# Layer 1's attention in fixed lags of tasks with its routing inside, and the experts' stores on GpSimd's queue

## The chip, the core and the metric

One core of a Trainium2 chip runs the whole kernel, a network of four layers. The metric is the device time of one execution in microseconds, the median of the runs shown.

## What is computed

The input is 32 sequences of 64 tokens with 256 features; `ctx_1024` has as many context rows of 128 features. Each layer adds a gated cross-attention and a gated mixture of eight experts, two per token:

```python
x = x + jnp.tanh(g_xattn[l]) * attention_l(_layernorm(x), ctx_1024, ...)
x = x + jnp.tanh(g_ffn[l]) * experts_l(_layernorm(x), ...)
```

Layer 1's attention, with 16 heads of 128 and norms on queries and keys:

```python
q = rmsnorm((hidden_states @ Wq).reshape(B, Sq, H, D), gq)
k = rmsnorm((encoder_hidden_states @ Wk).reshape(B, Skv, H, D), gk)
v = (encoder_hidden_states @ Wv).reshape(B, Skv, H, D)
scores = jnp.einsum('bqhd,bkhd->bhqk', q, k) * scale
out = jnp.einsum('bhqk,bkhd->bqhd', jax.nn.softmax(scores, axis=-1), v)
return out.reshape(B, Sq, H * D) @ Wo
```

Its experts have 176 hidden units; layer 0's have 128 and layer 2's 256. For each token the two largest of eight router logits choose the experts, and a softmax over the two gives their weights. Layer 3's experts, 16 units each, are computed densely, for every token.

## The kernel before

The 2048 tokens are 16 tiles of 128 rows, a tile being two sequences of 64. `x` stays in SBUF throughout. All matrix products are in float32. The engines run in blocks, one per stage; inside a block each engine has an order of its own, written out by hand, and semaphores join them.

**Layer 1's attention** (`normed_attention`, from L992). A prologue (`absorb_part`) first multiplies each head's value weights into its output weights, so the raw context rows serve as values. For a tile TensorE turns the normalised rows and the context (`turn_x`), makes eight products of 512 columns, four for queries and four for keys, alternately into two banks (`project`, L1028), turns each after its norm (`turn`, L1039), makes the scores of eight heads at a time as 32 products of 64 rows and 64 columns (`score`, L1048), turns the probabilities (`turn_probs`, L1055), multiplies them with the context rows (`values`, L1067) and sums over the heads (`sum_heads`, L1078). ScalarE squares each product (L1143), VectorE sums the squares per head (L1214), GpSimd adds epsilon and raises to the power -1/2 (L1200, L1202), VectorE applies the norm (L1221). The softmax has its maxima and subtraction on VectorE (`shift`) and one exponential per eight heads on ScalarE. `c_even` holds the context rows of the tile's two sequences in its first 64 rows and zeros in the others, `c_odd` the other way, so that a product over 128 rows takes the even or odd heads out of the turned probabilities:

```python
for a, c in enumerate((c_even, c_odd)):
    mm = pe.matmul(banks_o[2 * g + b][:, a * 256:(a + 1) * 256], c[:, b, :],
                   PT[:, g, :, b * SEQ:(b + 1) * SEQ], start=True, stop=True)
```

The second half of a tile's heads is finished in the turn of the next tile. The addition to `x` is L1256.

**Routing and experts** (`moe_part`, from L413), for layers 0 to 2. The first block works in four groups of four tiles: layernorm, turns, logits (L448), the choice of two experts, ranks of the tokens within an expert (L457, L459), places, then one indirect DMA per tile and choice that scatters the rows on GpSimd's queue (L514) into the DRAM tensor `expert_rows`. The same tensor takes all layers' rows; it is cleared once, at the start. From the counts VectorE makes a list of 39 blocks of 128 rows and the expert of each. The second block works through the 39 blocks: SyncE waits for all scatters, loads eight blocks of rows, and then alternates a store of finished rows (L652) with a load (L647), the DRAM address of each read from the list in SBUF; TensorE turns the rows, makes gate and up (L678), turns the hidden rows (L688), and makes down. The next attention gathers the rows of a tile with two indirect DMAs (`draw_rows`, L791) and adds them to `x` by their weights (`take_rows`).

**Layer 3's attention** (`masked_attention`, from L1306) has the same `values` with `c_even` and `c_odd` in four banks, copied by VectorE (L1501), and head sums at L1396.

## Time and profile before

| | |
|---|---|
| median of 3 runs | 2169.13 us (2167.49 to 2169.3) |
| the profiled execution | 2170.22 us, of it the span 2168.5 us |
| TensorE busy (share of the span) | 1760.0 us (81%) |
| VectorE | 1315.1 us (61%) |
| GpSimd | 670.7 us (31%) |
| ScalarE | 653.7 us (30%) |

In the profile's rows PE is TensorE's matrix product, PEld its loading of weights (beside PE), DVE VectorE, ACT ScalarE, POOL GpSimd, SPq the DMAs that SyncE issued; L12 is a line of the kernel. A row of the timeline is start, duration, engine, line, operation, result and operands, shape, how many instructions it takes together, and in brackets the idle time before it and who ended it. A row of waits has the waiting instruction, the one that released it, the sum, the count and the longest. A row of groups ends with busy time, mean ns of one, and idle time before. The granted clock is that of TensorE, 1 for its full rate. Ends of matrix products are modelled, and a few per cent of their records can be missing. Stages of the span: layer 1's attention 490.9 to 1015.0, its routing to 1078.5, its experts to 1195.0.

### The profile page before, as it was taken

To read this page: it belongs to the slowest core of one execution; us is meant where nothing else is said; L and a number is where in the kernel's file an instruction comes from. 1 tells how busy PE (TensorE), PEld (TensorE's weight loads), DVE (VectorE), ACT (ScalarE), POOL (GpSimd) and SP (SyncE) were. 2 spreads that over 40 slices of the span, in tenths; PEclk is the share of its full clock that TensorE was granted. 3 is DMA by queue.
4 is the path that set the end of the run, shared out by engine and by line. 5 is a ranking of instruction groups with operands and counts; after the bars stand their busy time and mean duration, and the time that the engine had idled before them with its cause. 6 is when DMAs were issued, how large, how long until landed. Compare 5 with 4: busy or idle time off the path is not lost. (4 is left out here: it accounts for less than half of the span.)

```text
span 2168.5 us, 32499 instructions
## 1 busy us (share of the span) xinstructions
PE 1760.0 (81%) x11092; PEld 1254.3 (58%) x11092; DVE 1315.1 (61%) x3022; ACT 653.7 (30%) x1452; POOL 670.7 (31%) x770
## 2 busy tenths in 40 slices
PE   3888874877999999998399477777659889999986
PEld 2445544654666565666365244444536689999975
DVE  1788874345666666666333589988623465565653
ACT  1334330333343334332033233333113322222211
POOL 2566546014343433332500345443420111100000
PEclk9888875898999999999599688888579999999986
DMA  9200014333000000000222400000422210000001
GB/s 367 91 4 6 4 40 155 110 102 95 18 12 15 18 18 12 6 7 20 93 89 82 151 19 18 14 19 2 143 85 88 71 31 24 25 22 13 11 3 39
DMA packets 101364, 116.34 MB, mean 54 GB/s; under 512 B 19402, under 2 KB 92500, under 8 KB 99156
## 3 DMA queue, kind: packets, MB, share of 16 engines
q1 hardware_dynamic: 88192, 70.99, 10.6%
q0 software_dynamic: 9216, 25.18, 3.6%
q10 hardware_dynamic: 3796, 18.09, 2.1%
q8 instruction: 93, 1.52, 0.3%
q14 instruction: 67, 0.55, 0.1%
HBM read 66.51 MB, written 47.71 MB: 53 GB/s over the span
## 5 line engine op out<-in xcount | busy, mean ns | idle before, releaser
L791 POOL DMA_INDIRECT drawn_rows<-expert_rows,slots_i x96 | 93.7, 976 | 383.6 <-DMA expert_rows<-qk_all 224.7
L1696 PE MATMUL bank_s<-qk_all,o_all 128*64 128x512 f32 x384 | 146.7, 900 | 70.9 <-DVE E L1948 51.2
L759 DVE SCALAR_TENSOR_TENSOR E<-E,bank_p 128x128 f32<-128x128 f32 (+2 forms) x117 | 40.9, 349 | 243.6 <-ACT E L727 243.6
L678 PE MATMUL bank_p<-ffn_w,E 128*128 x468 | 175.1, 498 | 4.9 <-DVE qn L764 3.5
L1636 POOL TENSOR_TENSOR qk_all<-o_all,head_mask 128x512 f32<-128x512 f32 (+1 forms) x64 | 112.9, 1784 | 132.9 <-ACT o_all L1800 98.1
L1202 POOL TENSOR_TENSOR rnorm<-ssq_e,minus_half 128x4 f32<-128x4 f32 x128 | 133.0, 1039 | 10.0
L1214 DVE TENSOR_REDUCE ssq<-stage 128x4 f32<-128x512 f32 x128 | 87.8, 686 | 64.9 <-ACT stage L1143 57.0
L1028 PE MATMUL bank_p<-attn_w,xcT 128*128 128x512 f32 x256 | 123.9, 607 | 0.6 <-ACT xcT L1136 0.6
L1345 PE MATMUL bank_p<-xcT,attn_w 128*128 128x128 f32 x1024 | 123.0, 279 | 1.2 <-ACT xcT L1421 1.2
L1345 PEld LDWEIGHTS bank_p<-xcT,attn_w 128*128 128x128 f32 x1024 | 119.5, 194 | 3.6 <-ACT xcT L1421 1.8
L213 POOL TENSOR_TENSOR var<-mv,ln_eps 128x1 f32<-128x1 f32 x64 | 17.5, 273 | 335.2 <-DVE mv L195 335.1
L1200 POOL TENSOR_TENSOR ssq_e<-ssq,rms_eps 128x4 f32<-128x4 f32 x128 | 29.4, 230 | 294.9 <-DVE ssq L1214 294.9
L668 PE MATMUL bank_t<-ident,PT 128*128 128x128 f32 x234 | 48.4, 290 | 88.4 <-DMA PT<-expert_rows 88.3
L1221 DVE TENSOR_TENSOR qn<-bank_p,rnorm 128x512 f32<-128x512 f32 x128 | 88.1, 689 | 51.4 <-POOL rnorm L1202 47.1
L1078 PE MATMUL bank_y<-attn_w,o_all 128*128 128x256 f32 x512 | 118.4, 380 | 0.8 <-DVE o_all L1250 0.8
L1078 PEld LDWEIGHTS bank_y<-attn_w,o_all 128*128 128x128 f32 x512 | 97.3, 190 | 33.5 <-issue 21.5
L1396 PE MATMUL bank_y<-attn_w,o_all 128*128 128x256 f32 x512 | 113.1, 379 | 0.0
L1814 ACT ACTIVATE E<-E 128x512 f32<-128x512 f32 x96 | 60.5, 630 | 174.5 <-DVE E L1948 174.5
L1696 PEld LDWEIGHTS bank_s<-qk_all,o_all 128*64 128x64 f32 x384 | 32.3, 186 | 139.2 <-issue 116.6
L1143 ACT ACTIVATE stage<-bank_p 128x512 f32<-128x512 f32 x128 | 76.3, 596 | 114.9 <-PE bank_p L1028 101.7
L1039 PE MATMUL bank_t<-ident,qn 128*128 128x128 f32 x512 | 81.9, 283 | 35.4 <-DVE qn L1221 35.1
L678 PEld LDWEIGHTS bank_p<-ffn_w,E 128*128 128x128 f32 x468 | 82.6, 197 | 46.5 <-issue 35.2
(328 smaller groups left out, 4001.6 us busy)
## 6 DMA issues: line engine op xcount, KB each, us to landing
expert_rows<-ffn_w ACTq DMA_DIRECT2D x1, 17280.0 KB, 46.7
PT<-expert_rows SPq DMA_DIRECT2D x117, 128.0 KB, 2.0
expert_rows<-qk_all SPq DMA_DIRECT2D x117, 128.0 KB, 1.7
c_tok<-in_ctx_dram SPq DMA_DIRECT2D x64, 64.0 KB, 1.9
attn_w<-in_L_xattn_Wq_dram SPq DMA_DIRECT2D x2, 2048.0 KB, 8.1
attn_w<-in_L_xattn_Wo_dram SPq DMA_DIRECT2D x2, 2048.0 KB, 15.2
ffn_w<-in_L_ffn_Wd_dram SPq DMA_DIRECT2D x3, 1024.0 KB, 11.9
ffn_w<-in_L_ffn_wi_dram SPq DMA_DIRECT2D x4, 512.0 KB, 27.5
```

Of the source, the lines that this page charges most:

```text
L678: mm = pe.matmul(bank_p[j % 2][:, 0:2 * hid], rowsT[:, j % 2, k, :], wgu[k][:, e, :], start=(k == 0), stop=(k == KC - 1))
L791: pool.indirect_dma_start(drawn_rows[:, i % DRAWN, n, :], None, scratch, bass.IndirectOffsetOnAxis(slots_i[:, i // GROUP, n, i % GROUP:i % ...
L1028: mm = pe.matmul(bank_p[0][:, :], xcT[:, k, :], wq[:, k, cols], start=(k == 0), stop=(k == KC - 1))
L1039: mm = pe.transpose(bank_t[j % 2][:, h * P:(h + 1) * P], qn[:, j % 2, h * P:(h + 1) * P], ident[:, :])
L1078: mm = pe.matmul(bank_y[:, 0:DIM], OT[:, h, :], w2[:, h, :], start=(h == 0), stop=(h == 15))
L1202: pool.tensor_tensor(rnorm[:, c], ssq_e[:, c], minus_half[:, 0:4], ALU.pow).then_inc(sem(rn), 1)
L1214: dve.tensor_reduce(ssq[:, 4 * j:4 * j + 4], stage[:, j % 2, :].rearrange("p (h d) -> p h d", h=4), AX, ALU.add).then_inc(sem(sqs), 1)
L1221: dve.tensor_tensor(qn[:, j % 2, :].rearrange("p (h d) -> p h d", h=4), bank_p[j % 2][:, :].rearrange("p (h d) -> p h d", h=4), rnorm[:, 4 ...
L1345: mm = pe.matmul(bank_p[j % 2][:, h * P:(h + 1) * P], m[:, k, 4 * j + h, :], xcT[:, k, :], start=(k == 0), stop=(k == KC - 1))
L1396: mm = pe.matmul(bank_y[:, 0:DIM], OT[:, 8 * g + h, :], w2[:, 8 * g + h, :], start=(g == 0 and h == 0), stop=(g == 1 and h == 7))
L1636: eng.tensor_tensor(kb[:, f, b, :, :], qkT_n[:, 2 + f, b * SEQ:(b + 1) * SEQ].unsqueeze(1).broadcast_to([P, in_half, SEQ]), head_mask[:, 0 ...
L1696: mm = pe.matmul(bank_s[g % 2][rows, :], qkT_n[:, f, rows], kb[:, f, b, h0:h0 + 8, :], start=True, stop=True)
```

## The change

Layer 1's `normed_attention` is written anew. Each engine runs a loop of 23 steps; in step n every task works on tile n minus a fixed lag (`on(task, n - lag)`). Products go to a ring of three banks (`bank_p` and `bank_t[1]`), all turns through one bank (`bank_t[0]`); three semaphores count how often a ring bank has been emptied. ScalarE squares in four pieces of 128 columns that also sum (`accum_out`). The maxima are made negative and added; the scale of the scores is put into the keys' gain, so that the exponential has none. The values use only the 64 rows that hold context, one half of the rows after the other and each into a bank of its own; `c_even` and `c_odd` become two buffers of full rows for alternate tiles.

The routing of layer 1 (layernorm, turn, logits, choice, rank, place, scatter) is done per tile inside that loop, at lags of five to seven steps; the count, the list of blocks and the gates come after it. Layer 1 scatters into a second DRAM tensor, cleared by ten DMAs (1.77 MB each) on SyncE's queue during tiles 2 to 11 of layer 0's attention. `moe_part` is split into `route_part` (layers 0 and 2, as before) and `expert_part` (layers 0 to 2), where SyncE only loads and GpSimd issues the stores; in layer 1 ScalarE issues the loads of the next weights at its start. Layer 3's `values` and `copy_pv` use the half rows too. `slots_i` and `gate_w` are flattened, and `draw_rows` is called once per choice.

```diff
+        scratch = [nc.dram_tensor(f"expert_rows_{n}", (SCRATCH_BLOCKS * P, DIM), F32, kind="Internal").ap() for n in range(2)]
...
+            def dve_apply(dve, i):
+                mv, rs = small(i, 6, 2), small(i, 8, 1)
+                dve.wait_ge(sem(rstd), at(rstd, i, 1))
+                if i >= XR:
+                    dve.wait_ge(scattered[i % XR], 32 * ((TILES // XR) * layer + i // XR))
+                dve.tensor_scalar(xn_r[:, i % XR, :], x[:, i, :], mv[:, 0:1], rs, ALU.subtract, ALU.mult)\
+                    .then_inc(sem(applied), 1)
...
+            def pe_rank(pe, i, bank):
+                pe.wait_ge(sem(chosen), at(chosen, i, 1))
+                pe.matmul(bank[:, 0:EXPERTS], earlier[:, :], small(i, 64, EXPERTS), start=True, stop=False)
+                return pe.matmul(bank[:, 0:EXPERTS], ones[:, :], carried[:, i, :], start=False, stop=True).then_inc(sem(ranked), 1)
...
+            def pool_scatter(pool, i, n):
+                pool.wait_ge(sem(slotted), at(slotted, i, 1))
+                if layer == 1 and i == 0 and n == 0:
+                    pool.wait_ge(other_cleared, 160)
+                pool.indirect_dma_start(scratch[layer % 2], bass.IndirectOffsetOnAxis(slots_i[:, n, i:i + 1].bitcast(U32), 0),
+                                        xn_r[:, i % XR, :], None).then_inc(scattered[i % XR], 16)
...
                     def load_rows(j):
                         if j >= RING:
                             sp.wait_ge(sem(x_turned), at(x_turned, j - RING, 1))
                         r = sp.value_load(block_row[0:1, j:j + 1], min_val=0, max_val=SCRATCH_BLOCKS - 1)
-                        sp.dma_start(rows_in[:, j % RING, :], scratch_blocks[r]).then_inc(rows_loaded[j % RING], 16)
-
+                        sp.dma_start(rows_in[:, j % RING, :], scratch_blocks[layer % 2][r]).then_inc(rows_loaded[j % RING], 16)
+
+                    for j in range(NB):
+                        load_rows(j)
+
+                @block.gpsimd
+                def _(pool):
                     def store_rows(j):
-                        sp.wait_ge(sem(kept), at(kept, j, 1))
-                        r = sp.value_load(block_row[0:1, j:j + 1], min_val=0, max_val=SCRATCH_BLOCKS - 1)
-                        sp.dma_start(scratch_blocks[r], rows_out[:, j % RING, :]).then_inc(rows_stored[j % RING], 16)
-
-                    for j in range(RING):
-                        load_rows(j)
+                        r = pool.value_load(block_row[0:1, j:j + 1], min_val=0, max_val=SCRATCH_BLOCKS - 1)
+                        pool.wait_ge(sem(kept), at(kept, j, 1))
+                        pool.dma_start(scratch_blocks[layer % 2][r], rows_out[:, j % RING, :]).then_inc(rows_stored[j % RING], 16)
+
                     for j in range(NB):
                         store_rows(j)
...
+                    if layer == 1:
+                        load_next(act, key)
...
+                if key == "l0x" and 2 <= i < 12:
+                    sp.dma_start(pieces(scratch[1])[:, i - 2, :], ffn_w[:, 8192:8192 + ZEROS]).then_inc(other_cleared, 16)
...
+            steps = TILES + 7
+
+            def in_turn(*places):
+                return {(kind, n - late, *j): place for place, (n, late, kind, *j) in enumerate(
+                    (n, *p) for n in range(steps) for p in places if 0 <= n - p[0] < TILES)}
+
+            turn_no = in_turn((6, "route"), (4, "qk", 0), (4, "qk", 1), (4, "qk", 2), (4, "qk", 3), (4, "qk", 4),
+                            (4, "qk", 5), (4, "qk", 6), (4, "qk", 7), (3, "x"))
+            job_no = in_turn((4, "qk", 1), (4, "qk", 2), (6, "logits"), (4, "qk", 3), (4, "qk", 4), (4, "qk", 5),
+                            (4, "qk", 6), (4, "qk", 7), (6, "rank"), (3, "qk", 0))
+            turn_done, turn_free = (S(n, len(turn_no), 1) for n in ("turns_done", "turns_copied"))
+            proj = S("projected", jobs)
+            job_free = [S(f"job_taken_{n}", -(-(len(job_no) - n) // 3), 1) for n in range(3)]
+            turn_bank = bank_t[0]
+            ring = [bank_p[0], bank_p[1], bank_t[1]]
...
-                            pe.wait_ge(sem(s["ce"]), at(s["ce"], i, 16))
-                            pe.wait_ge(sem(s["co"]), at(s["co"], i, 16))
-                        for a, c in enumerate((c_even, c_odd)):
-                            mm = pe.matmul(banks_o[2 * g + b][:, a * 256:(a + 1) * 256], c[:, b, :],
-                                           PT[:, g, :, b * SEQ:(b + 1) * SEQ], start=True, stop=True)
+                    def values(i, g):
+
+                        pe.wait_ge(sem(pT), at(pT, i, g + 1))
+                        if i >= 1 or g == 1:
+                            pe.wait_ge(sem(oT), at(oT, i, g))
+                        if g == 0:
+                            pe.wait_ge(sem(s["ce"][i % 2]), at(s["ce"][i % 2], i // 2, 32))
+                        for b in range(2):
+                            for a in range(2):
+                                half = slice(a * SEQ, (a + 1) * SEQ)
+                                mm = pe.matmul(values_bank(g, a)[:, b * 256:(b + 1) * 256], c_rows[i % 2][half, b, :],
+                                               PT[half, g, :, b * SEQ:(b + 1) * SEQ], start=True, stop=True)
                         mm.then_inc(sem(pv), 1)
...
+                    for n in range(steps):
+                        on(values, n - 5, 0)
+                        on(project, n - 4, 1)
+                        on(route_turn, n - 6)
+                        on(project, n - 4, 2)
+                        on(sum_heads, n - 5, 0)
+                        on(turn, n - 4, 0)
+                        on(turn_probs, n - 5, 1)
+                        on(route_logits, n - 6)
+                        on(project, n - 4, 3)
+                        on(turn, n - 4, 1)
+                        on(project, n - 4, 4)
+                        on(turn, n - 4, 2)
+                        on(project, n - 4, 5)
+                        on(values, n - 5, 1)
+                        on(turn, n - 4, 3)
+                        on(project, n - 4, 6)
+                        on(turn, n - 4, 4)
+                        on(project, n - 4, 7)
+                        on(score, n - 4, 0)
+                        on(turn, n - 4, 5)
+                        on(sum_heads, n - 5, 1)
+                        on(route_rank, n - 6)
+                        on(turn, n - 4, 6)
+                        on(sum_heads, n - 5, 2)
+                        on(turn, n - 4, 7)
+                        on(sum_heads, n - 5, 3)
+                        on(turn_x, n - 3)
+                        on(score, n - 4, 1)
+                        on(turn_probs, n - 4, 0)
+                        on(project, n - 3, 0)
+                    r["total"](pe)
...
                     def square(i, j):
                         act.wait_ge(sem(proj), at(proj, i, j + 1))
-                        if not (first(i) and j < 2):
+                        if j >= 2 or i >= 1:
                             act.wait_ge(sem(sqs), at(sqs, i, j - 1))
-                        act.activation(stage[:, j % 2, :], bank_p[j % 2][:, :], ACT.Square).then_inc(sem(sq), 1)
+                        if i >= 1:
+                            act.wait_ge(sem(sqe), at(sqe, i - 1, j + 1))
+                        bank = job_bank(("qk", i, j))
+                        for h in range(4):
+                            ins = act.activation(stage[:, j % 2, h * P:(h + 1) * P], bank[:, h * P:(h + 1) * P], ACT.Square,
+                                                 accum_out=ssq[:, 4 * j + h:4 * j + h + 1])
+                        ins.then_inc(sem(sqs), 1)
...
-                    def sum_squares(i, j):
-                        dve.wait_ge(sem(sq), at(sq, i, j + 1))
-                        if not first(i):
-                            dve.wait_ge(sem(normed), at(normed, i, j))
-                        dve.tensor_reduce(ssq[:, 4 * j:4 * j + 4], stage[:, j % 2, :].rearrange("p (h d) -> p h d", h=4),
...
+                    def find_max(i, g):
 
                         dve.wait_ge(sem(scores), at(scores, i, g + 1))
-                        src = bank_s[g][:, :].rearrange("p (h k) -> p h k", h=8)
-                        dve.tensor_reduce(smax[:, g, 0, :], src, AX, ALU.max).then_inc(sem(smx), 1)
+                        dve.tensor_reduce(smax[:, g, 0, :], bank_s[g][:, :].rearrange("p (h k) -> p h k", h=8), AX, ALU.max,
+                                          negate=True).then_inc(sem(smx), 1)
+
+                    def lower(i, g):
                         dve.wait_ge(sem(smx), at(smx, i, g + 1))
-                        dve.tensor_tensor(E[:, g, :, :], src, smax[:, g, 0, :].unsqueeze(2).broadcast_to([P, 8, SEQ]),
-                                          ALU.subtract).then_inc(sem(sub), 1)
+                        if i >= 1:
+                            dve.wait_ge(sem(p_turned), at(p_turned, i - 1, g + 1))
+                        dve.tensor_tensor(E[:, g, :, :], bank_s[g][:, :].rearrange("p (h k) -> p h k", h=8),
+                                          smax[:, g, 0, :].unsqueeze(2).broadcast_to([P, 8, SEQ]), ALU.add)\
+                            .then_inc(sem(lowered), 1)
...
+                    for n in range(steps):
+                        on(weigh, n - 5, 1)
+                        on(norm, n - 4, 0)
+                        on(norm, n - 4, 1)
+                        on(norm, n - 4, 2)
+                        on(choose, n - 6)
+                        on(normalise, n - 2)
+                        on(norm, n - 4, 3)
+                        on(norm, n - 4, 4)
+                        on(copy_pv, n - 5, 1)
+                        on(norm, n - 4, 5)
+                        on(find_max, n - 4, 0)
+                        on(norm, n - 4, 6)
+                        on(lower, n - 4, 0)
+                        on(norm, n - 4, 7)
+                        on(place, n - 6)
+                        on(weigh, n - 4, 0)
+                        on(add, n - 5)
+                        on(apply, n - 2)
+                        on(route_normalise, n - 5)
+                        on(take, n - 1)
+                        on(find_max, n - 4, 1)
+                        on(lower, n - 4, 1)
+                        on(route_apply, n - 5)
+                        on(copy_pv, n - 4, 0)
+                    list_blocks(dve, layer)
+                    r["dve_gates"](dve)
...
                         for a, c in enumerate((c_even, c_odd)):
-                            mm = pe.matmul(banks_o[n][:, a * 256:(a + 1) * 256], c[:, b, :],
-                                           PT[:, g, :, b * SEQ:(b + 1) * SEQ], start=True, stop=True)
+                            half = slice(a * SEQ, (a + 1) * SEQ)
+                            mm = pe.matmul(banks_o[2 * g + a][:, b * 256:(b + 1) * 256], c[half, b, :],
+                                           PT[half, g, :, b * SEQ:(b + 1) * SEQ], start=True, stop=True)
...
                     def copy_pv(i, n):
-                        g, b = n // 2, n % 2
-                        dve.wait_ge(sem(pv), at(pv, i, n + 1))
+                        g, a = n // 2, n % 2
+                        dve.wait_ge(sem(pv), at(pv, i, 2 * g + 2))
                         if n == 0 and not first(i):
                             dve.wait_ge(sem(y), at(y, i, 0))
-                        for a in range(2):
+                        for b in range(2):
                             ins = dve.tensor_copy(OT[:, 8 * g + a:8 * g + 8:2, b * SEQ:(b + 1) * SEQ],
-                                                  banks_o[n][:, a * 256:(a + 1) * 256].rearrange("p (h t) -> p h t", h=4))
+                                                  banks_o[n][:, b * 256:(b + 1) * 256].rearrange("p (h t) -> p h t", h=4))
```

## Rows read from the trace of the kernel before

**Rows 1.** Windows: stretch, length, busy PE, PEld, DVE, ACT, POOL, clock, DMA, GB/s.

```profile
490.90:1015.00 524.10, 475.53 (x2861) 314.85 (x2861) 341.31 (x635) 198.16 (x335) 195.70 (x309) 0.99 0.07 21
1015.00:1078.50 63.50, 26.04 (x115) 24.04 (x115) 29.76 (x170) 5.17 (x12) 35.97 (x40) 0.53 0.26 84
1078.50:1195.00 116.50, 114.43 (x468) 67.54 (x468) 42.81 (x117) 40.42 (x156) 0.00 (x0) 0.97 0.28 87
```

**Rows 2.** Waits, 530 to 990 us: waiter, releaser, us, times, longest.

```profile
PE bank_t L1039 <- DVE qn L1221: 27.8, 31, 0.9
PE bank_s L1055 <- DVE E L1242: 8.6, 14, 0.6
```

**Rows 3.** Timeline, attention (start, us): first projection, additions of tiles 0 and 14.

```profile
490.92 3.78 PE L1028 MATMUL bank_p<-attn_w,xcT 128*128 128x512 f32 x4 [0.58 <-ACT xcT L1136]
...
553.47 0.47 DVE L1256 SCALAR_TENSOR_TENSOR x<-bank_y,tanh_g,x 128x256 f32<-128x256 f32 x1
...
998.73 0.47 DVE L1256 SCALAR_TENSOR_TENSOR x<-bank_y,tanh_g,x 128x256 f32<-128x256 f32 x1
```

**Rows 4.** Timeline of one tile of the attention: values, scores, a turn.

```profile
745.69 0.62 PE L1067 MATMUL bank_o<-PT,c_even 128*128 128x256 f32 x2
...
747.53 1.01 PEld L1048 LDWEIGHTS bank_s<-qk_all 128*64 128x64 f32 x32 [0.33 <-issue]
747.53 1.15 PE L1048 MATMUL bank_s<-qk_all 128*64 128x64 f32 x32
...
757.42 0.66 PE L1039 MATMUL bank_t<-ident,qn 128*128 128x128 f32 x4 [0.92 <-DVE qn L1221]
```

**Rows 5.** Groups of instructions, 530 to 990 us: busy, mean ns, idle.

```profile
L1202 POOL TENSOR_TENSOR rnorm<-ssq_e,minus_half 128x4 f32<-128x4 f32 x117 | 121.7, 1040 | 9.2
...
L1214 DVE TENSOR_REDUCE ssq<-stage 128x4 f32<-128x512 f32 x117 | 80.3, 686 | 54.4 <-ACT stage L1143 46.6 <-DVE qn L1221 0.5
```

**Rows 6.** Timeline, layer 1's experts: two neighbouring ScalarE copies out of PSUM.

```profile
1176.15 0.28 ACT L739 ACTIVATE stage<-bank_s 128x128 f32<-128x128 f32 x1 [1.05 <-PE bank_s L688]
1176.33 0.26 ACT L741 ACTIVATE stage<-bank_s 48x128 f32<-48x128 f32 x1
```

**Rows 7.** Timeline, layer 1's routing: ranks and logits of a group of tiles.

```profile
1028.93 0.64 PE L457 MATMUL bank_o<-o_all,earlier 128*128 128x32 f32 x2 [0.19 <-DVE o_all L560]
...
1029.98 3.56 PE L448 MATMUL bank_s<-router,E 128*128 128x8 f32 x16
```

**Rows 8.** Timeline, from the attention's last addition to the experts' first load.

```profile
1014.49 0.48 DVE L1256 SCALAR_TENSOR_TENSOR x<-bank_y,tanh_g,x 128x256 f32<-128x256 f32 x1 [3.81 <-PE bank_y L1078]
...
1031.98 1.07 POOL L514 DMA_INDIRECT expert_rows<-qk_all,slots_i  x1 [6.23 <-DVE slots_i L577]
...
1071.24 0.96 POOL L514 DMA_INDIRECT expert_rows<-qk_all,slots_i  x1 [0.31 <-issue]
1076.32 8.03 SPq L647 DMA_DIRECT2D PT<-expert_rows  x8
```

**Rows 9.** Timeline, layer 0's experts: gate and up products of two early blocks.

```profile
394.85 1.13 PE L678 MATMUL bank_p<-ffn_w,E 128*128 x4
...
396.57 1.04 PE L678 MATMUL bank_p<-ffn_w,E 128*128 x4
```

**Rows 10.** Timeline, layer 0's experts: SyncE's queue, then the first gather.

```profile
446.02 0.35 SPq L652 DMA_DIRECT2D expert_rows<-qk_all  x1
447.14 0.33 SPq L647 DMA_DIRECT2D PT<-expert_rows  x1
...
467.46 4.18 SPq L652 DMA_DIRECT2D expert_rows<-qk_all  x4
...
473.97 0.99 POOL L791 DMA_INDIRECT drawn_rows<-expert_rows,slots_i  x1 [98.42 <-DMA expert_rows<-qk_all]
```

**Rows 11.** Timeline, layer 3's attention: a copy of values, then head sums.

```profile
1881.78 0.76 DVE L1501 COPY o_all<-bank_p 128x256 f32<-128x256 f32 x2
...
1883.31 7.07 PE L1396 MATMUL bank_y<-attn_w,o_all 128*128 128x256 f32 x32
```

594 lines of the change are left out of this document (341 added, 253 removed).

## The prediction

> **What bounds the kernel now.** I read the windows first. Layer 1's attention takes 524.1 us with TensorE 475.5 us busy at a granted clock of 0.99; then come 63.5 us with TensorE busy for 26.0 us at 0.53, the routing; then layer 1's experts, 116.5 us of which TensorE works 114.4 [rows 1]. So the attention is nearly bound by TensorE, the experts are, and the routing between them is a chain of short steps. Next the waits inside the attention: the turns of the normalised products wait 27.8 us for VectorE in 31 stops and the turns of the probabilities 8.6 us in 14 [rows 2]. These are 36.4 us of real stops in 460 us. The timeline gives the period: the additions of tiles 0 and 14 lie 445.26 us apart, so one tile takes 445.26/14 = 31.80 us [rows 3]; per tile the two waits are 36.4/(460/31.8) = 2.5 us. Modelled ends of matmuls reach some 0.1 us into each wait (45 waits, 0.3 us a tile), so I count 2.9 us of idle and 28.9 us of work.
>
> **Layer 1's attention, a steady tile.** (a) The lags. A product now waits in one of three banks, and by the new order two or three other products and turns stand between a product and its turn, over 5 us. Its chain is squares, sum, POOL's addition and power (1.04 us for the power alone), VectorE's product. I let all 2.9 us go. Late next is TensorE itself. (b) The squares. ScalarE does each product in four squares that also sum, and VectorE's reduction, eight of 686 ns, goes: 5.5 us less on VectorE [rows 5]. ScalarE pays: two neighbouring copies of 128 x 128 and 48 x 128 last 0.28 and 0.26 us and start 0.18 us apart [rows 6]. Four pieces thus cost 4 x 0.18 + 0.10 = 0.8 us at least and, if the sum is read out as a step of its own of the same length, 4 x 0.46 = 1.8 us. Eight jobs add 8 x (1.8 - 0.6) = 10 us at most to the 198.2/16.5 = 12 us that ScalarE works in a tile [rows 1]: 22 of 31, still under TensorE, so I cost this at nothing; the cover is the work between product and turn. (c) The routing on TensorE. Turns of two blocks of 128 columns are 0.22 us (a turn of four lasts 0.66 us with its latency [rows 4]). Logits are 3.56/4 = 0.89 us a tile. The rank's two products are 0.64 us each as records of a group of four tiles [rows 7], 1.2 us together; with eight columns instead of 32 they cannot be longer. Sum 2.3 us. VectorE gets some ten short steps (3 us) for the 5.5 us it loses, POOL two scatters of 1.0 us; neither comes near 30 us. (d) The values. They are eight products of 256 columns over all 128 rows with zeros in half of them, two records each: one half of a tile's values starts at 745.69 and the next work at 747.53, 8 records in some 1.75 us, so 3.5 us a tile. The new ones use the 64 rows that aren't zero, the two halves of the rows one after the other into two banks. The nearest row is the scores, also 64-row products on alternating halves: 32 records of 64 columns last 1.15 us, where 0.22 x 64/256 x 32 = 1.75 us would be their cost one by one: a ratio of 0.66 [rows 4]. I take it: 3.5 x 0.66 = 2.3, so -1.2 us. The ends are -1.75 (two at once throughout) and 0 (one by one). (e) The first load of weights of the scores shows 0.33 us of idle for "issue" [rows 4], a cost of going between whole and half rows; the values now add four such passages a tile, between 0 and 4 x 0.33 = 1.3 us. I take 0.3, since the values have covered loads of their own. The Trainium skill speaks for (d) in "TensorE: Matmul & The Clock Gate", Part 3: Packing small matmuls - row/col tiling: small matmuls in distinct row groups can run at the same time. It speaks against it in "TensorEngine Tiling (Array Packing)", Key Properties: changing the tiling drains the array. By the first alone the term would be -1.75, by the second up to 1.3 come back; the scores' row agrees with both in part.
> Period: 31.8 - 2.9 + 2.3 - 1.2 + 0.3 + 0.1 (new semaphore waits) = 30.4 us. Bounds 29.4 to 33. Fourteen periods give 14 x (30.4 - 31.8) = **-20 us**.
>
> **Its first tile.** From the first projection (490.92) to the first addition (553.47) are 62.6 us [rows 3], two periods less 1.0: tile 0 has no other tile's work beside it and pays every latency in turn, though its own TensorE work is about that of a period. Now the x turns and the first product of the next tile start up to two steps earlier and the addition comes in the middle of the second step. I take 62.6 - 9 = 53.6 us, bounds -12 and 0: **-9 us**. The last addition stays as far behind the last but one as before.
>
> **Routing after the attention.** Before: last addition 1014.49 + 0.48, first scatter 1031.98, last scatter 1071.24, first load 1076.32: 61.35 us from the end of the addition. The 32 scatters are 31 intervals of 39.26/31 = 1.27 us [rows 8], a POOL queue that nothing hides. After: only the last tiles' own chain is left. From addition to scatter that chain took 17.0 us for four tiles before; for one tile its VectorE steps are shorter but as many: 12 to 17 us. Lists and gates run beside the scatters. The last two scatters add 1.27, and 5.08 us lie between the last scatter's start and the first load [rows 8]. The sum is 17.0 + 1.3 + 5.1 = 23.4 at most, and 10 + 1.3 + 4.5 = 16 if short steps count and TensorE's turn, copy and rank of one tile take a third of four tiles' time. I take 16: **-45 us** (bounds -38 to -49). The clearing of the second scratch adds ten DMAs to SP's queue in layer 0's attention, ahead of context loads that have some 14 us to spare in a tile: 0.
>
> **Layer 0's experts.** Gate and up products of neighbouring blocks start 1.72 us apart early on [rows 9], but later SP's queue shows load and store 1.12 us apart, so a block takes 2.2 us: SP is the bound [rows 10]. Stores go to POOL now, so SP has 1.1 us a block. POOL's store is seen nowhere. It needs at least the interval between its scatters less the list of rows, and SP's 1.12 is the other neighbour: I take 1.9 to 2.0 us (a scatter's 1.27 [rows 8] and 0.7 for reading the block's number). I estimate that some 22 of 39 blocks go at SP's pace, the rest on the ring's eight loads and TensorE's pace ahead of it: 22 x (2.2 - 1.95) = 6: **-6 us**. If TensorE bounds instead (1.72): -11, with the queue's tail -17; at 2.5 us a store: +10. The Trainium skill, "DMA: Bandwidth & Descriptors", puts a first byte of a DMA from POOL at about 1 us and above that of SP; the last store's 4.18 us [rows 10] would grow by some 0.5 us. Layer 1's experts are bound by TensorE (114.4 of 116.5 us, 2.93 us a block [rows 1]) and layer 2's, which are wider, are no shorter, so a store of 2 us hides in both: 0.
>
> **Layer 3's attention.** The same half-row values, -1.2 us of TensorE's 21.2 us a tile, but the copies of values end at 1882.54 and the head sums begin at 1883.31 [rows 11]: they wait on VectorE and the copy now needs both halves of a pair. I take a quarter: 16 x -0.3 = **-5 us**, bounds -20 and +7.
>
> **Ends of the expert stages.** ScalarE issues five loads ahead of its first copy in layer 1's experts, and all 39 loads of rows run ahead as far as the ring lets them: **+2 us** (0 to +5).
>
> Sum: -20 - 9 - 45 - 6 - 5 + 2 = -83 us. The profiled execution took 2170.2 us; 2170.2 - 83 = **2087 us**. Its time lies 1.1 us above the median of the three runs, less than I can resolve.
>
> **Rivals.** A: half-row values don't overlap and only switch: 1.2 us a tile is missing and the switches cost more in layer 1 (20 us) and layer 3 loses its 5 and 7 more: 2087 + 20 + 12 = 2119. For it: TensorE starts its products in order and the new values alternate halves only once per 256 columns, the scores every 64. Against: the scores' ratio of 0.66. B: the order or ScalarE becomes the bound. If a piece of a square costs 0.46 us, copies of turns wait behind squares in ScalarE's order, the one turn bank passes that on, and 2.6 us of the stops come back: period 33, +39 us, 2126. Against: 22 us of work in 30. C, the slower side: POOL's store of 3.5 us. All 39 blocks in three layers go by POOL's pace: layer 0 38 x (3.5 - 2.2) = 49, layer 1 38 x (3.5 - 2.93) = 22, layer 2 not more, say 15, and the 6 us counted above are lost: 92 us against the 83, so 2179. It decides from 3.4 us a store. Against: POOL's scatters with their lists go in 1.27 us. D, better: stores of at most 1.7 us (-11 more), half-row values at half the price in both layers with no cost of switching (14 x 0.8 = 11 and 7 us): 2058. That the change does nothing to the routing is excluded by its own order: layer 1's is in the loop.
>
> **How the numbers follow.** Forecast with its own range 2075 to 2100: 0.51. A 0.2, B 0.1, C 0.04, D 0.15. The range for 8 in 10 is 2048 to 2128: it takes in D, A and B at their centres and leaves out C and the edges of B and D. About 0.2% (4 us) is what a measurement of this kernel can tell from no change. Faster 0.95 (all but C and the rest of B), same 0.01, slower 0.04.
>
> **What would show it.** Additions of layer 1's attention 30.4 us apart (31.7 is A, 33 is B); a half of values in about 1.1 us instead of 1.75; no stop of a turn over 0.5 us; from last addition to layer 1's first load of rows 16 us; POOL's stores in layer 0's experts 1.9 to 2.0 us apart; layer 3's tiles 20.9 us. A tile at 31.8 us with long waits for ScalarE, or experts of layer 1 well over 116 us, would make it wrong.

## The result and the profile after

The changed kernel takes 2040.05 us (median of 4 runs, 2038.91 to 2040.72) against 2169.22 us; the ratio is 0.9406, 95% interval 0.9389 to 0.9422. That is 129 us less where 83 were forecast, and below the range (2048 to 2128). The profiled execution has a span of 2038.2 us against 2168.5.

The windows of the changed kernel: layer 1's attention, thirteen of its middle tiles, the stretch from attention to experts, the experts. Columns as in [rows 1].

```profile
477.20:934.50 457.30, 451.27 (x3011) 306.59 (x3011) 288.40 (x714) 264.89 (x1246) 241.23 (x368) 0.99 0.11 32
555.90:918.96 363.06, 363.06 (x2460) 248.24 (x2460) 235.53 (x590) 215.82 (x1014) 199.60 (x301) 1.00 0.08 24
934.50:950.20 15.70, 3.08 (x12) 2.58 (x12) 6.96 (x31) 0.60 (x2) 5.00 (x6) 0.56 0.10 34
950.20:1077.00 126.80, 114.48 (x468) 67.53 (x468) 43.70 (x122) 41.60 (x157) 21.15 (x40) 0.93 0.29 89
```

In the second line TensorE is busy for all of the 363.06 us: the stops of [rows 2] are gone. The third line stands where 63.5 us of routing stood [rows 1].

The timeline, with the start in front: the first projection, the additions of tiles 0, 14 and 15, the last two scatters and the first load of rows (they answer to [rows 3] and [rows 8]).

```profile
477.21 1.22 PE L1218 MATMUL bank_p<-attn_w,xcT 128*128 128x512 f32 x1 [0.58 <-ACT xcT L1325]
...
527.99 0.48 DVE L1491 SCALAR_TENSOR_TENSOR x<-bank_y,tanh_g,x 128x256 f32<-128x256 f32 x1 [1.10 <-PE bank_y L1269]
...
918.96 0.48 DVE L1491 SCALAR_TENSOR_TENSOR x<-bank_y,tanh_g,x 128x256 f32<-128x256 f32 x1 [1.10 <-PE bank_y L1269]
...
934.10 0.48 DVE L1491 SCALAR_TENSOR_TENSOR x<-bank_y,tanh_g,x 128x256 f32<-128x256 f32 x1 [2.98 <-PE bank_y L1269]
...
942.13 0.96 POOL L697 DMA_INDIRECT expert_rows<-E,slots_i  x1 [3.32 <-DVE slots_i L691]
943.39 1.16 POOL L697 DMA_INDIRECT expert_rows<-E,slots_i  x1 [0.30 <-issue]
950.29 0.35 SPq L768 DMA_DIRECT2D PT<-expert_rows  x1
```

The period is (918.96 - 527.99)/14 = 27.93 us; the first addition comes 50.8 us after the first projection, and the first load 15.7 us after the last addition's end.

The difference of the two spans by stages, each measured between the same two events in both traces:

| stage | before | after | change | forecast |
|---|---|---|---|---|
| layer 0's experts, first load to first gather | 94.4 | 81.4 | -13.0 | -6 |
| layer 1's attention, first tile | 62.6 | 50.8 | -11.8 | -9 |
| fourteen periods | 445.3 | 391.0 | -54.3 | -20 |
| last addition to first load (starts) | 61.8 | 16.2 | -45.6 | -45 |
| experts of layers 1 and 2, first load to next gather | 253.5 | 261.0 | +7.5 | +2 |
| layer 3's attention from its first addition, and the rest | 384.2 | 374.8 | -9.4 | -5 |
| everything else | 866.7 | 863.0 | -3.7 | 0 |

Unchanged stages differ by some 5 us from one trace to another (the time to the first load is 377 to 383 us, layer 2's attention and routing 391 to 395 us in the traces of this study), so no cause was looked for behind the last line. One line holds most of the miss: the period, 34 of 46 us.

### The profile page after: what moved, and what is told of

It reads as the page before. It is cut to its first block and busy times, and to the rows that moved or that the text cites. A ratio compares the mean times of both kernels' runs of the same rounds, so it can differ in the third digit from the quotient of the medians.

```text
span 2038.2 us, 33530 instructions
## 1 busy us (share of the span) xinstructions
PE 1680.6 (82%) x11140; PEld 1195.0 (59%) x11140; DVE 1237.2 (61%) x2964; ACT 714.6 (35%) x2353; POOL 746.9 (37%) x911
## 5 line engine op out<-in xcount | busy, mean ns | idle before, releaser
L778 POOL DMA_DIRECT2D expert_rows<-qk_all x117 | 63.4, 542 | 275.6 <-DVE qk_all L895 274.3
L1876 POOL TENSOR_TENSOR qk_all<-o_all,head_mask 128x512 f32<-128x512 f32 (+1 forms) x64 | 112.0, 1771 | 130.5 <-ACT o_all L2040 95.9
L1634 PE MATMUL bank_y<-attn_w,o_all 128*128 128x256 f32 x512 | 118.0, 385 | 10.5 <-DVE o_all L1740 10.5
L1269 PE MATMUL bank_y<-attn_w,o_all 128*128 128x256 f32 x512 | 121.2, 380 | 1.2 <-DVE o_all L1484 1.2
L1634 PEld LDWEIGHTS bank_y<-attn_w,o_all 128*128 128x128 f32 x512 | 94.9, 190 | 33.6 <-DVE o_all L1740 21.9
L1336 ACT ACTIVATE stage<-bank_p 128x128 f32<-128x128 f32 x344 | 90.9, 287 | 46.7 <-PE bank_p L1218 35.7
L1269 PEld LDWEIGHTS bank_y<-attn_w,o_all 128*128 128x128 f32 x512 | 93.5, 190 | 18.9 <-issue 9.0
L1876 DVE TENSOR_TENSOR qk_all<-o_all,head_mask 128x512 f32<-128x512 f32 (+1 forms) x64 | 99.4, 1592 | 2.9 <-ACT o_all L2048 2.8
L1666 ACT ACTIVATE qk_all<-bank_p 128x512 f32<-128x512 f32 x64 | 38.2, 597 | 173.8 <-PE bank_p L1582 173.8
L790 PEld LDWEIGHTS bank_t<-ident,PT 128*128 128x128 f32 x234 | 33.5, 146 | 105.6 <-DMA PT<-expert_rows 71.5
## 6 DMA issues: line engine op xcount, KB each, us to landing
attn_w<-in_L_xattn_Wo_dram SPq DMA_DIRECT2D x2, 2048.0 KB, 16.2
ffn_w<-in_L_ffn_Wd_dram SPq DMA_DIRECT2D x3, 1024.0 KB, 11.8
```

The costliest lines, as they stand in the source:

```text
L778: pool.dma_start(scratch_blocks[layer % 2][r], rows_out[:, j % RING, :]).then_inc(rows_stored[j % RING], 16)
L790: mm = pe.transpose(bank_t[j % 2][:, k * P:(k + 1) * P], rows_in[:, j % RING, k * P:(k + 1) * P], ident[:, :])
L1269: mm = pe.matmul(bank_y[:, 0:DIM], OT[:, h, :], w2[:, h, :], start=(h == 0), stop=(h == 15))
L1336: ins = act.activation(stage[:, j % 2, h * P:(h + 1) * P], bank[:, h * P:(h + 1) * P], ACT.Square, accum_out=ssq[:, 4 * j + h:4 * j + h + 1])
L1634: mm = pe.matmul(bank_y[:, 0:DIM], OT[:, 8 * g + h, :], w2[:, 8 * g + h, :], start=(g == 0 and h == 0), stop=(g == 1 and h == 7))
L1876: eng.tensor_tensor(kb[:, f, b, :, :], qkT_n[:, 2 + f, b * SEQ:(b + 1) * SEQ].unsqueeze(1).broadcast_to([P, in_half, SEQ]), head_mask[:, 0 ...
```

## The experiments

All are edits of the changed kernel, timed in 4 runs each. Periods are the distance of the additions of tiles 0 and 14, divided by 14. In a second set of runs the changed kernel itself was timed again beside the last two experiments:

> The changed kernel itself, to compare the experiments within one set of runs: 2040 us, period 27.93 us.

Measured: 2040.90 us (2039.32 to 2042.64), period 27.93 us. Differences from 2040 us below that are under 2 us mean nothing.

### Do the half rows of the values overlap?

`full_rows`:

```diff
-                                half = slice(a * SEQ, (a + 1) * SEQ)
-                                mm = pe.matmul(values_bank(g, a)[:, b * 256:(b + 1) * 256], c_rows[i % 2][half, b, :],
-                                               PT[half, g, :, b * SEQ:(b + 1) * SEQ], start=True, stop=True)
+                                mm = pe.matmul(values_bank(g, a)[:, b * 256:(b + 1) * 256], c_rows[i % 2][:, b, :],
+                                               PT[:, g, :, b * SEQ:(b + 1) * SEQ], start=True, stop=True)
```

> The changed kernel (2040.05 us) with layer 1's values over all 128 rows again, in the same two banks (the products then also add what belongs to the other heads). Theory, the half rows overlap: a record of the values goes from 0.133 us back to 0.236 us, 16 records a tile, so the period of the additions goes from 27.93 to 29.6 us and the time to 2040 + 16 x 1.64 = 2066 us. Rival, the gain of the period came from waits alone and half rows gave little: period 27.9 to 28.2, time 2040 to 2045 us.

`one_half`:

```diff
-                                half = slice(a * SEQ, (a + 1) * SEQ)
+                                half = slice(0, SEQ)
```

> The changed kernel with all of layer 1's values taken from the first 64 rows (the second half's heads get the first half's products). The products are as small as in the changed kernel, but no two neighbours use different rows. Theory, products in different row halves run at the same time: without it each costs as a full one, period 29.6 us and 2066 us. Rival, a product over 64 rows is cheaper by itself: period 27.9, time 2040 us.

Measured: `full_rows` 2057.61 us (2056.29 to 2059.30), period 28.90; `one_half` 2073.25 us (2071.31 to 2076.47), period 29.64. The values of one half of the heads, timeline of the changed kernel, with the products before and behind them:

```profile
641.49 1.88 PE L1218 MATMUL bank_t<-attn_w,xcT 128*128 128x512 f32 x4
643.30 0.48 PE L1258 MATMUL bank_o<-PT,c_odd 64*128 64x256 f32 x1
643.30 0.48 PE L1258 MATMUL bank_s<-PT,c_odd 64*128 64x256 f32 x1
643.62 0.38 PE L1258 MATMUL bank_o<-PT,c_odd 64*128 64x256 f32 x1
643.62 0.38 PE L1258 MATMUL bank_s<-PT,c_odd 64*128 64x256 f32 x1
643.83 0.38 PE L1258 MATMUL bank_o<-PT,c_odd 64*128 64x256 f32 x1
643.84 0.38 PE L1258 MATMUL bank_s<-PT,c_odd 64*128 64x256 f32 x1
644.05 0.38 PE L1258 MATMUL bank_o<-PT,c_odd 64*128 64x256 f32 x1
644.06 0.38 PE L1258 MATMUL bank_s<-PT,c_odd 64*128 64x256 f32 x1
644.36 1.13 PE L1220 MATMUL bank_p<-attn_w,xcT 128*128 128x512 f32 x2
```

The same of `full_rows`:

```profile
647.58 1.88 PE L1218 MATMUL bank_t<-attn_w,xcT 128*128 128x512 f32 x4
649.30 0.59 PE L1257 MATMUL bank_o<-PT,c_odd 128*128 128x256 f32 x2
649.74 0.59 PE L1257 MATMUL bank_s<-PT,c_odd 128*128 128x256 f32 x2
650.17 0.59 PE L1257 MATMUL bank_o<-PT,c_odd 128*128 128x256 f32 x2
650.60 0.59 PE L1257 MATMUL bank_s<-PT,c_odd 128*128 128x256 f32 x2
651.03 1.02 PE L1220 MATMUL bank_p<-attn_w,xcT 128*128 128x512 f32 x2
```

And of `one_half`:

```profile
650.25 0.70 PE L1258 MATMUL bank_o<-PT,c_odd 64*128 64x256 f32 x2
650.79 0.59 PE L1258 MATMUL bank_s<-PT,c_odd 64*128 64x256 f32 x2
651.22 0.59 PE L1258 MATMUL bank_o<-PT,c_odd 64*128 64x256 f32 x2
651.65 0.59 PE L1258 MATMUL bank_s<-PT,c_odd 64*128 64x256 f32 x2
652.17 1.12 PE L1220 MATMUL bank_p<-attn_w,xcT 128*128 128x512 f32 x2
```

In the changed kernel two products, one in each half of the rows, start at the same time (643.30 twice), and the next pair follows after 0.32 us, the later ones after 0.21 to 0.22. With full rows a row of two records takes 0.43 to 0.44 us, 0.216 each. With 64 rows that are all the same half the records again come one by one, 0.216 us apart: a product over half the rows is no cheaper by itself, only two side by side are. By the distance of starts, over twelve tiles, the values' 16 records take 2.13 us a tile in the changed kernel, 3.45 in `full_rows` and 3.84 in `one_half`.

Going from whole rows to half rows and back has a price of its own. The four products ahead of the values take 1.81 us to the values' start (641.49 to 643.30) and 1.72 with full rows (647.58 to 649.30); the first distance inside the values is 0.10 us longer than the others; and the record behind them starts 0.30 us after the last (644.06 to 644.36) where 0.22 would do. `one_half` pays this and has no overlap, `full_rows` has neither, so the two runs part the terms: the passages cost 29.64 - 28.90 = 0.74 us a tile (four passages, 0.35 us of it in the records around the values: 6.97 + 3.81 us for the queries' and keys' products against 6.88 + 3.61, and 3.64 against 3.58 for the turns), and the overlap gives 29.64 - 27.93 = 1.71 us, which is eight records of 0.216. Together that is 0.97 us.

My expectation of 29.6 us and 2066 us for `full_rows` had taken 3.77 us for the full rows from the kernel before, where other work stands behind the values (below), and forgot the passages. For `one_half` the same two errors cancel: the expected 29.6 came, by another sum than mine. Its time lies 7 us above the expected 2066, outside the fourteen periods: the profiled execution spent 3.1 us more in the last tile and 4.3 us more after the last addition than that of the changed kernel.

### What does the routing cost inside the loop?

`routing_after` takes the routing's tasks out of the four loops, gives the ring and the turn bank only the eight products and nine turns of a tile, and runs the old block behind the attention:

```diff
-            if layer != 1:
+            if True:
                 route_part(layer, key, w_count[key])
...
-                        on(route_turn, n - 6)
...
-                        on(route_logits, n - 6)
...
-                        on(route_rank, n - 6)
...
+                        if g == 0 and layer == 1:
+                            pool.wait_ge(other_cleared, 160)
```

> The changed kernel with layer 1's routing in a block of its own after the attention, as before. Theory, the routing costs TensorE 0.95 us a tile in the loop: period 27.93 - 0.95 = 27.0 us (-15 us) and 61.5 us instead of 16.0 us between the last addition and the first load (+45.5): 2070 us; the logits' records are again 0.22 us apart where the granted clock is near 0.5, against 0.091 us at 1.0 in the loop. Rival, by the prediction's price of 2.3 us a tile: period 25.6, 2049 us.

Measured: 2070.03 us (2068.88 to 2073.22), period 26.86, and 61.7 us again between the starts of last addition and first load. The loop pays 27.93 - 26.86 = 1.07 us for the routing. Its logits, in the timeline of the block behind the attention (`routing_after`):

```profile
939.64 2.28 PE L451 MATMUL bank_s<-router,E 128*128 128x8 f32 x10
```

and inside the loop of the changed kernel:

```profile
649.86 0.51 PE L652 MATMUL bank_t<-router,PT 128*128 128x8 f32 x4
```

Ten records in 2.28 us at a granted clock near 0.5 are 0.22 us each; in the loop, at 1.00, the four start 0.09 us apart. Turns, logits and ranks of the routing take 0.22 + 0.37 + 0.36 = 0.95 us of the tile together; the other 0.1 us lies in the records next to them.

### What did the order by lags bring alone?

`lags_alone` is `routing_after` with the values of `full_rows`.

> The changed kernel with layer 1's routing after the attention and its values over all rows: of the attention's change only the order by lags, the three banks and the squares of ScalarE are left (the values then also add what belongs to other heads). Theory, the terms add up: 26.86 us a tile (routing after) + 0.98 (full rows against half rows) = 27.8 us, so the new order by itself took 4.0 us from 31.80; 2070 + 17.6 = 2088 us. Rival, the prediction's 28.9 us of work a tile is right and something else gave 1.1 us: period 28.9 us, 2104 us.

Measured: 2086.39 us (2084.94 to 2087.98), period 27.84. Of its windows, 340 us in the middle of the attention:

```profile
560.00:900.00 340.00, 340.00 (x2202) 242.65 (x2201) 190.79 (x384) 198.98 (x935) 148.85 (x234) 1.00 0.05 15
```

The terms add up to 0.02 us: 27.84 - 0.98 (half rows) + 1.07 (routing) = 27.93. The order and its banks and squares took 31.80 - 27.84 = 3.96 us a tile, with TensorE busy throughout and as many products of the same shapes as before. Nor do stops hide between its records: neighbouring starts lie 0.43 us apart for 512 columns, 0.216 for 256 and 0.109 for 128, all through, but for some 0.1 us more at or next to passages into half rows and out. So TensorE's work of a tile was about 27.84 us before, not 28.9.

### Three banks or two, and where the sums are made

`ring_of_two`:

```diff
...
-            ring = [bank_p[0], bank_p[1], bank_t[1]]
+            ring = [bank_p[0], bank_p[1]]
...
-                return ring[job_no[k] % 3]
+                return ring[job_no[k] % 2]
...
```

> The changed kernel with two banks for the products instead of three, in the same order of tasks. Theory, the third bank carries the chain of squares, sum, power and norm, some 4.5 us from the end of a product to its norm: with two banks a product must wait for the norm of the one before the last, between whose start and its own there lie only 2 to 3 us of other work, so TensorE stops again, 0.3 to 1.5 us at some of ten jobs: period 30 to 33 us, 2075 to 2120 us. Rival, the order of the turns alone does it: 27.9 to 28.2 us, 2040 to 2045 us.

`sums_on_vector`, with `sum_squares(j + 1)` ahead of each `norm(j)` in VectorE's loop:

```diff
...
-                        for h in range(4):
-                            ins = act.activation(stage[:, j % 2, h * P:(h + 1) * P], bank[:, h * P:(h + 1) * P], ACT.Square,
-                                                 accum_out=ssq[:, 4 * j + h:4 * j + h + 1])
-                        ins.then_inc(sem(sqs), 1)
+                        act.activation(stage[:, j % 2, :], job_bank(("qk", i, j))[:, :], ACT.Square).then_inc(sem(sq), 1)
...
+                    def sum_squares(i, j):
+                        dve.wait_ge(sem(sq), at(sq, i, j + 1))
+                        if i >= 1:
+                            dve.wait_ge(sem(sqe), at(sqe, i - 1, j + 1))
+                        dve.tensor_reduce(ssq[:, 4 * j:4 * j + 4], stage[:, j % 2, :].rearrange("p (h d) -> p h d", h=4),
+                                          AX, ALU.add).then_inc(sem(sqs), 1)
...
```

> The changed kernel with one square of 512 columns per product on ScalarE and the sum by a reduction on VectorE (eight of 0.69 us a tile), as before. Theory, squares and sums are off the path in either form: VectorE goes from 18.1 to 23.6 us of 27.9 busy, ScalarE from 16.6 to some 5 us less, TensorE never stops: period 27.9 to 28.2 us, 2040 to 2045 us. Rival, VectorE's reduction was a part of what ended the turns before, and in its order the norms come late again: at least 1 us a tile, from 2056 us on.

Measured: `ring_of_two` 2126.63 us (2125.17 to 2127.79), period 33.51, longer than before the change; `sums_on_vector` 2086.74 us (2085.78 to 2090.22), period 31.06. Windows of the two, in this order:

```profile
560.00:900.00 340.00, 306.19 (x1941) 201.97 (x1941) 187.54 (x467) 171.09 (x799) 164.40 (x245) 0.96 0.07 23
```

```profile
560.00:900.00 340.00, 310.90 (x2073) 208.39 (x2072) 254.06 (x591) 136.16 (x240) 169.89 (x261) 1.00 0.08 24
```

What TensorE waits for in `ring_of_two` (us, times, longest):

```profile
PE bank_p L1218 <- DVE qn L1450: 24.3, 10, 2.4
PE bank_p L1220 <- DVE qn L1450: 9.2, 16, 0.7
```

and in `sums_on_vector`:

```profile
PE bank_t L1227 <- DVE qn L1444: 11.9, 11, 1.1
PE bank_p L1218 <- DVE qn L1444: 11.0, 7, 1.6
PE bank_t L1218 <- DVE qn L1444: 6.3, 4, 1.6
```

With two banks the products themselves (L1218, L1220) stop, up to 2.4 us, for the norm that empties their bank, and the span loses 87 us: the third bank is worth 5.6 us a tile in this order. Some 3.3 us of them are these stops; beside them the granted clock is lower, 0.96 against 1.00, and stops can hide behind modelled ends. The period lies above my 30 to 33. With the sums on VectorE the norms come late, for turns and for banks, although VectorE is busy for only 254 of 340 us (75%). It stands idle at its sums for the squares (560 to 915 us):

```profile
DVE ssq L1453 <- ACT stage L1332: 37.5, 33, 1.9
```

My expectation there was wrong: the sums are not indifferent. Two causes remain, VectorE's load and the second passage of the chain through VectorE's order, and one run tells them apart.

`reductions_beside` leaves the sums on ScalarE and adds the same number of reductions of other data at the same places:

```diff
+                    def load_only(i, j):
+                        dve.tensor_reduce(spare[:, 4 * j:4 * j + 4], ones4[:, :].rearrange("p (h d) -> p h d", h=4), AX, ALU.add)
...
+                        on(load_only, n - 4, 1)
                         on(norm, n - 4, 0)
...
```

> The changed kernel with eight reductions of 512 columns a tile added on VectorE, at the places that the sums had in the kernel with sums on VectorE (31.06 us a tile), but of data that is always there and into a place that nobody reads. Theory, it was the second passage through VectorE's order: a sum waits for its square, and the norms, copies and maxima behind it wait with it. Then the load alone (0.69 us each, 5.5 us a tile, VectorE 85% busy) costs little: period 27.9 to 28.7 us, 2040 to 2053 us. Rival, VectorE's load itself: its work is then as large as with the sums, and the period is about as long, 30.5 to 31.5 us, 2080 to 2095 us.

Measured: 2050.13 us (2047.26 to 2050.81), period 28.32. Its window:

```profile
560.00:900.00 340.00, 337.90 (x2270) 228.43 (x2269) 271.46 (x643) 199.74 (x937) 187.18 (x283) 1.00 0.08 25
```

VectorE is busier here (80%) than with the sums on it, and yet the period grows by only 0.39 us of 3.13. So the load by itself is not the cause of the other 2.7 us; the place of the sum in the chain is. Two things can act there: a sum stands in VectorE's order until its square is there, and what is behind it stands too; and the chain from a product to its norm has one step on another engine more. From a product's first square to its norm's start it takes 2.97 us on average in the changed kernel, 3.57 with the load beside it and 4.62 with the sums on VectorE. The two were not separated, and other places of the sums in the order were not tried.

### The stores' queue

`sp_stores` puts the stores back as in the kernel before (store, then load, on SyncE):

```diff
...
-                @block.gpsimd
-                def _(pool):
-                    def store_rows(j):
-                        r = pool.value_load(block_row[0:1, j:j + 1], min_val=0, max_val=SCRATCH_BLOCKS - 1)
-                        pool.wait_ge(sem(kept), at(kept, j, 1))
-                        pool.dma_start(scratch_blocks[layer % 2][r], rows_out[:, j % RING, :]).then_inc(rows_stored[j % RING], 16)
+                    def store_rows(j):
+                        sp.wait_ge(sem(kept), at(kept, j, 1))
+                        r = sp.value_load(block_row[0:1, j:j + 1], min_val=0, max_val=SCRATCH_BLOCKS - 1)
+                        sp.dma_start(scratch_blocks[layer % 2][r], rows_out[:, j % RING, :]).then_inc(rows_stored[j % RING], 16)
...
```

> The changed kernel with the stores of finished rows back on SyncE's queue, alternating with the loads. Theory, SyncE's queue bounded layer 0 and GpSimd's queue costs 3 us at the end of each of three stages: layer 0's blocks go from 1.72 back to 2.2 us (+16 us), last store to first gather from 5.1 to 2.6 us in layer 1 and by as much in the others (-9 us): 2047 us. Rival, the later end of the stages has nothing to do with the queue: +13 us in layer 0 and nothing in the others, 2053 us.

Measured: 2053.43 us (2050.35 to 2056.29). First load to next gather: 94.6 us in layer 0 (81.4 with GpSimd's queue), 124.3 in layer 1 (126.7), 131.9 in layer 2 (134.3). The median is the rival's 2053 us, but the stages are the theory's: longer by 13 us in layer 0 and shorter by 2.4 us in each of the others. The rest lies in stages that the edit leaves alone (layer 2's attention and routing took 395.3 us here, 391.4 in the changed kernel), and the four runs are 6 us apart. SyncE's queue bounds layer 0: it issues nearly without a pause, one DMA every 1.1 us, so a block every 2.2 us.

```profile
445.38 0.36 SPq L773 DMA_DIRECT2D expert_rows<-qk_all  x1
446.51 0.33 SPq L768 DMA_DIRECT2D PT<-expert_rows  x1
447.61 0.36 SPq L773 DMA_DIRECT2D expert_rows<-qk_all  x1
```

The last stores of layer 0's experts and the gathers after them, in the changed kernel:

```profile
450.55 0.54 POOL L778 DMA_DIRECT2D expert_rows<-qk_all  x1 [1.24 <-DVE qk_all L895]
452.27 0.54 POOL L778 DMA_DIRECT2D expert_rows<-qk_all  x1 [1.17 <-DVE qk_all L895]
453.42 0.54 POOL L778 DMA_DIRECT2D expert_rows<-qk_all  x1 [0.62 <-issue]
454.66 0.54 POOL L778 DMA_DIRECT2D expert_rows<-qk_all  x1 [0.69 <-issue]
460.25 1.02 POOL L914 DMA_INDIRECT drawn_rows<-expert_rows,slots_i  x1 [5.05 <-issue]
```

In steady state a store comes every 1.7 us and waits for its rows, so TensorE sets the pace (its blocks are 1.72 us apart, as in [rows 9]). Where two rows are ready, stores follow after 1.15 and 1.24 us: GpSimd's queue is nearly as fast as SyncE's 1.1 us, not 1.95 us a store. But 5.6 us lie between the last store's start and the first gather, against 2.7 us before (471.3 to 473.97).

`both_ends` gives the last four stores of each stage to SyncE, behind its loads, and moves the loads of the next weights in layer 1:

```diff
...
+                    for j in range(NB - 4, NB):
+                        store_rows(sp, j)
...
-                    for j in range(NB):
-                        store_rows(j)
+                    for j in range(NB - 4):
+                        store_rows(pool, j)
...
-                    if layer == 1:
-                        load_next(act, key)
...
+                        if layer == 1 and j == 15:
+                            load_next(sp, key)
```

> The changed kernel with the last four stores of a stage on SyncE's queue behind its loads (35 stay on GpSimd's) and the next weights of layer 1 issued by SyncE behind its sixteenth load of rows instead of by ScalarE at the start. Theory, a block in which GpSimd's last instruction is a DMA ends 2.5 to 3 us later, and the weights' loads delay the second block of rows by 2 us: three stages give 2.5 each and layer 1's start 2, together -9 to -10 us: 2031 us. Rival, the ends are late for another reason (a store from GpSimd anywhere in the block): -2 us, 2038 us.

Measured: 2028.85 us (2027.65 to 2029.48), ratio to the kernel before 0.9348 (0.9332 to 0.9365), the fastest of all. First load to next gather: 77.6, 121.8 and 130.5 us, so 3.8, 4.9 and 3.8 us less than in the changed kernel, 12.5 in all. Its timeline at the end of layer 1's experts:

```profile
1053.94 0.54 POOL L762 DMA_DIRECT2D expert_rows<-qk_all  x1 [2.29 <-DVE qk_all L899]
...
1056.08 8.61 SPq L762 DMA_DIRECT2D expert_rows<-qk_all  x4
...
1066.91 1.02 POOL L919 DMA_INDIRECT drawn_rows<-expert_rows,slots_i  x1 [12.43 <-DMA expert_rows<-qk_all]
```

The stages of layers 0 and 2 show the stores alone, 3.8 us each, of which 3.0 us lie between the last store's start and the first gather (5.6 to 2.6 and 8.1 to 5.1). In layer 1 that distance shrinks by 2.5 us, and `routing_after`, which issues the next weights' loads in the routing's block, has the stage at 124.5 us, 2.2 less than the changed kernel, with all stores still on GpSimd: so about half of the 4.9 us is the weights' loads.

### Layer 3's values

`layer3_full`:

```diff
-                            half = slice(a * SEQ, (a + 1) * SEQ)
-                            mm = pe.matmul(banks_o[2 * g + a][:, b * 256:(b + 1) * 256], c[half, b, :],
-                                           PT[half, g, :, b * SEQ:(b + 1) * SEQ], start=True, stop=True)
+                            mm = pe.matmul(banks_o[n][:, a * 256:(a + 1) * 256], c[:, b, :],
+                                           PT[:, g, :, b * SEQ:(b + 1) * SEQ], start=True, stop=True)
...
```

> The changed kernel with layer 3's values over all rows and its copies as before (the unused rows hold data instead of zeros, so other heads are added). Theory, the half rows gave layer 3's whole gain: period from 20.86 back to 21.2 us and some 6 to 9 us in all, 2048 us; the half rows save 1 us of TensorE's time a tile, of which VectorE's copies give only a third. Rival, the stage's gain came from elsewhere (the rows gathered by single calls, or the second DRAM tensor): 2040 us.

Measured: 2047.75 us (2047.38 to 2049.55), period 21.20 as before the change, against 20.79: 6.9 us are 2047.75 less the 2040.90 of `after_again`. From the first to the last addition of layer 3's attention the traces have 308.5 us with full rows, as before the change, and 302.0 with half rows. So the half rows are the whole of that attention's gain.

## Why the prediction was wrong, step by step

**The period, the step that failed.** 30.4 us were forecast, 27.93 came. Two of its terms were mis-sized, and they make 2.4 of the 2.5 us:

- *The idle time that the lags remove:* 2.9 us forecast (2.8 net), 3.96 measured by `lags_alone`. I had taken the stops of [rows 2] plus 0.3 us and called the rest, 28.9 us, work. But much of the waiting doesn't show as idle time, as ends of matmuls are modelled: a record of 512 columns is drawn 0.59 us long though the next can start after 0.43 (the row at 641.49: 3 x 0.43 + 0.59 = 1.88), so the first 0.16 us of a stop behind it, and all of a shorter stop, are hidden. I had allowed 0.1 us a stop, and only for stops that show. In distances of starts, the lines of the tile before held 2.5 us of stops that show, and 1.47 us more than the same lines take in `lags_alone`: 7.40 us for the queries' products that take 6.87 in `lags_alone`, 3.94 for turns that take 3.55, 1.20 for the turns of probabilities against 0.93, 3.77 for values against 3.45, 7.07 for head sums against 6.91; the keys' products and the turn of x took 0.19 less than there. (That 0.19 and as much of the values' 0.32 are one thing, the passage into the scores' half rows, which stood behind the values before and stands behind those two now. The rest I take for hidden stops; the largest part, in front of turns, has records of products that are followed after 0.59 us instead of 0.43.) Fourteen tiles of 1.16 us are 16 us of the miss.
- *The routing's products:* +2.3 us forecast, +1.07 measured by `routing_after`. The logits were priced at 0.89 us and take 0.37: the price came from [rows 7], records in a stretch with a granted clock of 0.53 [rows 1]; in the loop, at 1.00, they cost less than half. Both numbers stood in the groups that I cited, and I didn't put them together. The ranks were priced at 1.2 us and take 0.36: here I had added up two durations of 0.64 us, each with the latency of its last record and each for a group of four tiles. 17 us of the miss.

The half rows came out right as a sum and not in their parts: forecast -1.2 and +0.3 for the passages, 0.9 us net; measured -1.71 and +0.74, 0.97 net. The overlap is complete, the far end of the stated bounds (-1.75), and the four passages cost more than twice what I took, 0.19 us each. The ratio of 0.66 read from the scores holds both, and so the net was met, partly by luck. Rival A is refuted by the pairs that start together, and the net stands by `full_rows`. Of what the Trainium skill says in "TensorE: Matmul & The Clock Gate", Part 3: Packing small matmuls - row/col tiling, the traces agree that products in distinct row groups run side by side (two starts at 643.30), and `one_half` shows that it needs distinct ones. By the Trainium skill, "TensorEngine Tiling (Array Packing)", Key Properties, a change of the tiling mode drains the array; the passages here, 0.74 us a tile, agree with that.

**The squares** were costed at nothing on ScalarE's side, and that held: ScalarE is busy for 215.8 of 363.1 us and the period is TensorE's work. The four pieces of one product, with the reads of their sums, in the changed kernel:

```profile
703.32 0.28 ACT L1336 ACTIVATE stage<-bank_p 128x128 f32<-128x128 f32 x1 [0.52 <-PE bank_p L1218]
703.49 0.20 ACT L1336 ACTIVATION_READ_ACCUMULATOR stage<-bank_p 128x1 f32 x1
703.58 0.27 ACT L1336 ACTIVATE stage<-bank_p 128x128 f32<-128x128 f32 x1
...
704.24 0.22 ACT L1336 ACTIVATION_READ_ACCUMULATOR stage<-bank_p 128x1 f32 x1
```

The read is an instruction of its own, but it overlaps with the square before it and the one behind it: pieces start 0.25 us apart, four take 1.14 us, inside my bounds of 0.8 and 1.8. So rival B's piece of 0.46 us did not come about. What I missed is on the other side: taking the sums away from VectorE is itself worth 3.1 us a tile (`sums_on_vector`), for at most 0.4 of it because of VectorE's load. It is part of the 3.96. So is the third bank, 5.6 us; the two overlap, as what is missing in either brings TensorE's stops back.

**The first tile** gave 11.8 us (9 forecast, bounds 0 to 12); no run tested why. **The routing's tail** was right in its sum: 15.7 us from the end of the last addition to the first load (16 forecast), -45.6 us. Its parts were 7.6 us to the last but one scatter (10 forecast), 1.3 to the next and 6.9 from there to the first load (4.5 forecast), so two errors cancel here too.

**Layer 0's experts** gave 13.0 us where 6 were forecast. The direction and the bound (SyncE's queue) were right, as `sp_stores` shows; the price of a store on GpSimd, 1.9 to 2.0 us, was wrong: 1.15 to 1.24 us. It was put together from a scatter's interval and 0.7 us for the block's number, but both steps are in the 1.15 to 1.24 us. The better case, TensorE as the bound at 1.72 us, came true, less 2.9 us at its end. Rival C, a store of over 3.4 us, is far off.

**The ends** cost more than forecast, +7.5 us in layers 1 and 2 instead of +2. In layer 1 the second block's rows reach TensorE 2.1 us after the first block's (953.62 and 955.69, the turns of the rows), where they were 1.15 us apart in `both_ends` (947.24 and 948.39), and the first block's rows came 3.3 us after the first load's start instead of 2.1. That is the weights' loads, 2.2 us by `routing_after`. After each stage the next starts about 2.5 to 3 us later. **Layer 3** gave 6.9 us by its experiment, 5 forecast; the table's 9.4 holds 2.8 us of what follows the attention, which varies by as much between traces.

In sum, of the 46 us too little, 34 are the period, 7 layer 0, 3 the first tile, 4 layer 3, less 5.5 at the ends; the rest is within what unchanged stages vary by. All terms had the right sign. The range was too narrow at its lower end because its better case left the work of the tile at the value that was wrong.
